# Prefix matrices by groups of chunks, the back stage by halves, and a dummy TensorE product with each link of the own chunks' chain

### Which function is being tuned?

```python
x = x + attn_a(norm(x))   # RWKV-like scan: state = k*v + exp(decay)*state
x = x + ffn(norm(x))      # 8 experts, 128 -> 512 -> 128, gated, all of them used
x = x + attn_b(norm(x))
x = x + ffn(norm(x))      # the same weights
```

```python
def step(wkv, x):
    d, a, n, rk, v, r = x
    tmp = einsum('bhj,bhjk->bhk', a * n, wkv)
    wkv = d[..., None] * wkv - n[..., None] * tmp[:, :, None, :] + v[..., None] * rk[:, :, None, :]
    return wkv, einsum('bhij,bhj->bhi', wkv, r)
...
out = out + bonus                 # sum(r*rk) * 0.2 * v * bonus_mult
out = norm(out) * ln_g + ln_b
out = mlp(out * gate)             # 128 -> 153 -> 128
```

### What does the change do?

- One dummy product goes with each link of the own chunks' chain, between `turn_move` and `local_state`; `unfold` now waits for the previous `hop_copy`.
- The prefix matrices are spread in four groups of 8 chunks, each by 8 products of 64 columns, instead of four groups of two columns of every matrix, each by 2 products of 256 columns. The chain's first links wait for their own group. The two transposes ahead of it are two operations with waits of their own.
- The own part of the output (`local`) is transposed, scaled and added to the bonus ahead of the links (`later_own`); TensorE adds the rest onto it as it turns the output.
- The back stage, from `y0` to `back_add`, and the statistics and norm behind it, is done in two halves of 128 tokens.
- `TIMES`, `LEAD` and `WARM` have new values, so the order of the instructions changes in the whole program. The dummy products ahead of `spread` and `blocks` go, and those ahead of `back` become 30 and 10.

```diff
-IDLE = 0
-FILL = 0.2 * IDLE
+IDLE = 1
+FILL = 0.22 * IDLE
...
-        ("mid_T", 0): (14, None), ("mid_T", 1): (25, None), ("gate", 0): (2, None), ("spread", 0): (5, None), ("blocks",): (59, None),
-        ("back",): (57, None), ("back_T",): (10, None), ("o_hid",): (4, None), ("o_out",): (1, None), ("ffn", 4): (8, None),
-        ("route", 4): (3, None)}
+        ("mid_T", 0): (11, None), ("mid_T", 1): (27, None), ("gate", 0): (2, None), ("tok_low", 3): (2, None), ("back", 0): (30, None),
+        ("back", 1): (10, None), ("back_T", 0): (2, None), ("o_hid", 0): (2, None), ("o_out", 0): (1, None), ("o_out", 1): (2, None),
+        ("ffn", 4): (9, None), ("route", 4): (3, None)}
...
-            op("pe", "unfold", (c,), ("hop", c))
+            op("pe", "unfold", (c,), ("hop_copy", c - 1) if c else ("hop", c))
...
+def spread_of(u, c):
+    return 2 * (c // GROUP) + u
...
-    op("dve", "turned", (0,), ("cut",) + END_OF_PREFIX, gathered_by(*END_OF_PREFIX))
+    op("dve", "turned", (0,), ("cut",) + END_OF_PREFIX)
+    op("dve", "turned", (3,), gathered_by(*END_OF_PREFIX))
     for n in range(4):
         op("pe", "spread", (n,), ("turned", 0), ("picks",), takes=[(("spread", n), ("chain_in", n))])
         op("act", "chain_in", (n,), ("spread", n))
     for c in range(HALF):
         for u in (0, 1):
-            op("dve", "link_mul", (u, c), ("chain_in", 3), ("link", u, c - 1) if c else ("chain_start",))
+            op("dve", "link_mul", (u, c), ("chain_in", spread_of(u, c)) if c % GROUP == 0 else None, ("link", u, c - 1) if c else ("chain_start",), ("turned", 3), ("later_own",))
...
+    op("dve", "later_own", (), ("read", STEPS // READ - 1), ("bonus",), ("own_cum",))
+    op("dve", "turned", (2,), ("hop_copy", NC - 2), ("turned", 1))
...
-    op("dve", "y0", (), ("joined",), ("read", STEPS // READ - 1))
-    op("dve", "through", (), ("y0",))
-    op("dve", "back_out", (), ("through",), ("bonus",), ("own_cum",))
     op("act", "gelu_table", (1,), ("stitch_copy",), ("own_gate",))
-    op("pe", "back_turn", (), ("back_out",), takes=[(("back",), ("back_norm", 0))])
-    turn("back", 0, ("back_turn",))
-    op("pe", "back_T", (0,), ("back_norm", 0), takes=[(("back_T",), ("back_z",))])
-    op("act", "back_z", (), ("back_T", 0))
-    op("dve", "gated", (), ("back_z",))
-    op("pe", "o_hid", (), ("gated",), takes=[(("o_hid",), ("o_gelu",))])
-    op("act", "o_gelu", (), ("o_hid",), ("gelu_table", 1))
-    op("act", "exp_table_2", (), ("o_gelu",))
+    for i in range(TILES):
+        op("dve", "y0", (i,), ("joined",), ("read", STEPS // READ - 1), ("through", i - 1) if i else None)
+        op("dve", "through", (i,), ("y0", i))
+        op("dve", "back_out", (i,), ("through", i), ("later_own",))
+        op("pe", "back_turn", (i,), ("back_out", i), takes=[(("back", i), ("back_norm", i))])
+        op("dve", "back_stats", (i,), ("back_turn", i))
+        op("pool", "back_rstd", (i,), ("back_stats", i))
+        op("dve", "back_norm", (i,), ("back_rstd", i))
+        op("pe", "back_T", (i,), ("back_norm", i), takes=[(("back_T", i), ("back_z", i))])
+        op("act", "back_z", (i,), ("back_T", i))
+        op("dve", "gated", (i,), ("back_z", i))
+        op("pe", "o_hid", (i,), ("gated", i), takes=[(("o_hid", i), ("o_gelu", i))])
+        op("act", "o_gelu", (i,), ("o_hid", i), ("gelu_table", 1))
+        op("pe", "o_out", (i,), ("o_gelu", i), takes=[(("o_out", i), ("back_add", i))])
+        op("dve", "back_add", (i,), ("o_out", i))
+    op("act", "exp_table_2", (), ("o_gelu", TILES - 1))
     op("act", "silu_table", (), ("exp", FFNS - 1))
-    op("pe", "o_out", (), ("o_gelu",), takes=[(("o_out",), ("back_add",))])
-    op("dve", "back_add", (), ("o_out",))
...
-                act.activation(chain[:, :, :, 2 * n:2 * n + 2].rearrange("p c i j -> p j i c"),
-                               bank("spread", n)[:].rearrange("p (j i c) -> p j i c", j=2, i=N), ACT.Copy).then_inc(S["chain_in"], 1)
+                first = GROUP * (n // 2) + HALF * (n % 2)
+                act.activation(chain[:, first:first + GROUP, :, 0:N].rearrange("p c i j -> p j i c"),
+                               bank("spread", n)[:].rearrange("p (j i c) -> p j i c", j=N, i=N), ACT.Copy).then_inc(S["chain_in"], 1)
...
             def unfold(c):
+                if c:
+                    pe.wait_ge(*done("hop_copy", c - 1))
                 turn_move(c)
+                for _ in range(IDLE):
+                    mm(bank("hops", (c + 1) % 2)[:, 2 * TOK - P:], ident[:], ident[:])
                 if c < NC - 2:
                     local_state(c + 1)
...
-                mm(dst[:, 0:TOK], pick[:, 2 * n, :], fin_T)
-                mm(dst[:, TOK:2 * TOK], pick[:, 2 * n + 1, :], fin_T).then_inc(S["spread"], 1)
+                first = GROUP * (n // 2) + HALF * (n % 2)
+                for j in range(N):
+                    ins = mm(dst[:, N * GROUP * j:N * GROUP * (j + 1)], pick[:, j, :], fin_T.rearrange("p (i c) -> p i c", c=NC)[:, :, first:first + GROUP])
+                ins.then_inc(S["spread"], 1)
...
+            def back_turn(i):
+                pe.wait_ge(*done("back_out", i))
+                dst = take("back", i)[:, 0:C]
+                pe.wait_ge(*done("later_own"))
+                mm(dst, tile(bonus, i), ident[:], stop=False)
+                mm(dst, tile(o_ch, i), ident[:], start=False).then_inc(S["back_turn"], 1)
...
+            def o_hid(i):
+                pe.wait_ge(*done("gated", i))
+                dst = take("o_hid", i)
+                mm(dst[:, 0:P], pack[:, OW1_AT:OW1_AT + P], tile(o_lane, i))
+                mm(dst[0:ER, P:2 * P], pack[:, OW1_AT + P:OW1_AT + EH], tile(o_lane, i)).then_inc(S["o_hid"], 1)
+            def o_out(i):
+                pe.wait_ge(*done("o_gelu", i))
+                dst = take("o_out", i)[:, 0:C]
+                mm(dst, tile(hid[:, 1, :], i), w2(3), stop=False)
+                mm(dst, tile(hid[0:97, 3, :], i), pack[0:97, O2R_AT:O2R_AT + C], start=False).then_inc(S["o_out"], 1)
...
+                if c % GROUP == 0:
+                    dve.wait_ge(*done("chain_in", spread_of(u, c)))
                 if c == 0:
-                    dve.wait_ge(*done("chain_in", 3))
-                    dve.wait_ge(*done("turned", 0))
+                    dve.wait_ge(*done("turned", 3))
                     dve.wait_ge(*done("chain_start"))
+                    dve.wait_ge(*done("later_own"))
...
+            def first_read(i):
+                dve.wait_ge(*done("joined"))
+                dve.wait_ge(*done("read", STEPS // READ - 1))
+                if i:
+                    dve.wait_ge(*done("through", i - 1))
+                r = own_reads[:, HS * i:HS * (i + 1), :].rearrange("p s (h k) -> p s h k", h=HL)
+                for n in range(HS):
+                    step.inc(dve.tensor_tensor(big[:, n].rearrange("p (h j k) -> p h j k", h=HL, j=N), w0.rearrange("p j (h k) -> p h j k", h=HL),
+                                               r[:, n].unsqueeze(2).broadcast_to((P, HL, N, N)), ALU.mult))
+                step.wait()
+                dve.tensor_reduce(y0[:, i], big[:].rearrange("p s (x k) -> p (s x) k", k=N), AX_X, ALU.add).then_inc(S["y0"], 1)
+            def through(i):
+                dve.wait_ge(*done("y0", i))
+                trans = ring[:, HS * i:HS * (i + 1), :].rearrange("p s (x i m) -> p (s x) i m", i=N, m=M2)[:, :, :, 0:N]
+                step.inc(dve.tensor_tensor(big.rearrange("p s (x i j) -> p (s x) i j", i=N, j=N), trans,
+                                           y0[:, i].rearrange("p (x j) -> p x j", j=N).unsqueeze(2).broadcast_to((P, HS * HL, N, N)), ALU.mult))
+                step.wait()
+                dve.tensor_reduce(tile(o_lane, i), big.rearrange("p s (x j) -> p (s x) j", j=N), AX_X, ALU.add).then_inc(S["through"], 1)
+            def back_out(i):
+                dve.wait_ge(*done("through", i))
+                dve.wait_ge(*done("own_cum"))
+                step.inc(dve.transpose(tile(o_ch, i), tile(o_lane, i)))
+                step.wait()
+                dve.tensor_tensor(steps(tile(o_ch, i)), steps(tile(o_ch, i)), own_cum[:, HS * i:HS * (i + 1), :], ALU.mult).then_inc(S["back_out"], 1)
...
+                step.inc(dve.transpose(o_ch[:], local[:]))
                 step.wait()
                 step.inc(dve.tensor_tensor(steps(o_ch[:]), steps(o_ch[:]), own_cum[:], ALU.mult))
                 step.wait()
-                dve.tensor_tensor(o_ch[:], o_ch[:], bonus[:], ALU.add).then_inc(S["back_out"], 1)
-            def gated():
-                dve.wait_ge(*done("back_z"))
+                dve.tensor_tensor(bonus[:], bonus[:], o_ch[:], ALU.add).then_inc(S["later_own"], 1)
```

More of the change, by code:

```diff
@@ L48 @@
 QS = T // TOK
+HS = STEPS // TILES
 OWN_PASS = 1
@@ L105 @@
          ("r", 1): 0.84, ("r", 2): 1.05, "mid_T": 0.44, "mid_out": 1.06, "ffn_T": 0.44, "route": 0.49, "bias_sum": 1.5, "front_T": 0.44,
```

(132 more changed lines are left out.)

61 lines of the change are left out of this document (19 added, 42 removed), and 7 rows, old and new, of the table LEAD.

### What did one profiled run look like?

The page is one execution under the profiler, slowest core; times in us unless marked ns, Lnnn a source line. Parts: engine busy times, 40 slices in busy tenths (PEclk is TensorE's granted clock), DMA queues, the critical chain, the costliest instruction groups (busy, mean ns, idle before and its releaser), DMA issues. The chain is left out here.

```text
span 344.0 us, 6748 instructions; the slowest of 8 cores (341.0 to 344.0 us)
## 1 busy us (share of the span) xinstructions
PE 326.5 (95%) x2473; PEld 313.5 (91%) x2473; DVE 244.7 (71%) x630; ACT 153.0 (44%) x283; POOL 139.4 (41%) x199
## 2 busy tenths in 40 slices
PE   8898899999999999999999999979989999789996
PEld 8688799999999999999998999869989999589996
DVE  3688867444436999899999998968973978244433
ACT  0961326325579477953277534382114020352220
POOL 3296992000111376665343369976960000100000
PEclk9999899999999999999999999695558999999999
DMA  6995000000000000000000000000000000000000
GB/s 156 320 328 209 3 0 3 3 0 2 0 2 0 2 3 0 3 0 3 0 2 0 3 1 2 0 3 0 1 2 0 0 3 2 0 2 0 2 0 17
DMA packets 3776, 9.24 MB, mean 27 GB/s; under 512 B 672, under 2 KB 1312, under 8 KB 3616
## 3 DMA queue, kind: packets, MB, share of 16 engines
q1 hardware_dynamic: 3456, 8.54, 7.8%
q10 hardware_dynamic: 288, 0.28, 0.3%
HBM read 8.69 MB, written 0.13 MB: 26 GB/s over the span
## 5 line engine op out<-in xcount | busy, mean ns | idle before, releaser
L1258 PE MATMUL bank<-z_hi,w_lo 128*128 128x256 f32 x320 | 99.5, 311 | 0.7 <-DVE h_buf L1679 0.4
L1258 PE MATMUL bank<-z_lo,w_hi 128*128 128x256 f32 x320 | 90.5, 283 | 0.0
L1258 PE MATMUL bank<-z_hi,w_hi 128*128 128x256 f32 x320 | 90.3, 282 | 0.0
L1258 PE MATMUL bank<-w_down,h_buf 128*128 128x128 f32 x640 | 83.6, 275 | 0.0
L1110 ACT ACTIVATE s_buf<-bank 128x512 f32<-128x512 f32 x80 | 47.5, 598 | 81.0 <-PE bank L1258 80.3
L1679 DVE TENSOR_TENSOR h_buf<-s_buf,bank 128x512 f32<-128x512 f32 x80 | 54.6, 682 | 37.7 <-PE bank L1258 31.8
L1258 PEld LDWEIGHTS bank<-w_down,h_buf 128*128 128x128 f32 x640 | 77.7, 191 | 0.0
L1258 PEld LDWEIGHTS bank<-z_hi,w_lo 128*128 128x128 f32 x320 | 61.3, 192 | 1.7 <-issue 0.6
L1258 PEld LDWEIGHTS bank<-z_hi,w_hi 128*128 128x128 f32 x320 | 61.4, 192 | 0.3
L1258 PEld LDWEIGHTS bank<-z_lo,w_hi 128*128 128x128 f32 x320 | 60.8, 190 | 0.0
L1258 PE MATMUL bank<-ident 128*128 128x128 f32 x430 | 55.3, 290 | 1.6 <-POOL early L921 1.6
(11 more groups left out here) (239 smaller groups left out, 520.9 us busy)
## 6 DMA issues: line engine op xcount, KB each, us to landing
ring<-in_gate_up SPq DMA_DIRECT2D x4, 512.0 KB, 8.6
w_down<-in_down SPq DMA_DIRECT2D x8, 256.0 KB, 10.9
pack<-in_pack SPq DMA_DIRECT2D x1, 1164.5 KB, 17.8
lanes<-in_gate_up SPq DMA_DIRECT2D x2, 512.0 KB, 11.8
x<-in_x SPq DMA_DIRECT2D x4, 128.0 KB, 4.8
fields<-in_gate_up SPq DMA_DIRECT2D x1, 512.0 KB, 14.0
work<-in_gate_up SPq DMA_DIRECT2D x1, 512.0 KB, 15.8
keep<-in_mask SPq DMA_DIRECT2D x1, 384.0 KB, 18.0
```

Source lines behind the costliest of these rows:

```text
L1258: return pe.matmul(dst, lhs, rhs, start=start, stop=stop, **kw)
```

### How fast was the old version?

| | us |
|---|---|
| median of 3 runs | 345.4 (345.28 to 345.77) |
| profiled execution | 346.05, its span 344.0 (slowest of 8 cores, 341.0 to 344.0) |
| PE busy | 326.5 (95%) |
| VectorE (DVE) busy | 244.7 (71%) |
| ScalarE (ACT) busy | 153.0 (44%) |
| GpSimd (POOL) busy | 139.4 (41%) |

### What was predicted before the run?

The prediction took TensorE as the bound up to the last front pass, then from about 215 us a chain of short dependent work. Gains of 1.5 + 2.5 + 3.0 = 7.0 us gave 338.4 us, range 335.0 to 342.0.

### What happened to the run time?

Run time went up by 1.9%.

The changed kernel takes 352.4 us (median; 351.1 to 353.1) against 345.6 us for the kernel before: the ratio is 1.0193, with a 95% interval of 1.0158 to 1.0228. It is slower by 6.8 us, where 338.4 us were forecast. All times are from executions in which neither die ran at a lower clock than the other; the kernel with the old spreading alone had none, and is read from the cores of its profiled execution that kept their clock.

What follows compares the result with a forecast made beforehand.

Steps and rivals of the forecast that it cites:

- The own chain is hidden behind the prefix steps.: Own chunks' chain: runs behind VectorE's and GpSimd's prefix steps; only the last front pass is on the path.
- A link with the dummy takes 0.90 us.: Own chunks' chain: eight products a link at 0.11 us each, full clock, 0.90 us, against 1.2 us now.
- The clock holds.: Own chunks' chain: dummies keep TensorE's clock full; the last front pass, 3.25 us before, gives back about 1.5 us.
- The spreading gains 2.5 us.: Spreading: 64 products take 3.5 us; second link 2.2 us earlier, split transposes 0.6 us more; counted as 2.5 us.
- The case of a TensorE at half clock: Dummies fail or TensorE idles before spreading: second link at 7 + 1.4 us, expert order 3 us; about 347 us; slower 0.04.
- The back stage gains 3 us.: First reading product to last token turn, 23.7 us: two 0.42 us additions go, half-column steps save 2.8, 0.8 taken back.

### Why was the prediction wrong?

The forecast was 338.4 us; the changed kernel takes 352.4 us, where the kernel before takes 345.6.

**The main cause is the order of the own chunks' links on TensorE: the change put `unfold` ahead of the `hop` of its number in 17 of 30 links, which made the chain late for the work that waits for it.** With each `unfold` put back behind its `hop`, and nothing else altered, the changed kernel took 345.9 us, the time of the kernel before (ratio 0.9987, 0.9956 to 1.0019). The order costs this much only together with the work that the change added on TensorE: with the order left as it was, and both the dummies and the small spreading products taken out, the kernel took 346.3 us. In the order of the change a link takes 2.1 us at half clock (two in 4.2 us), in the plain order 1.73 us, in the kernel before 1.3 us. The medians of the cores say where the 5.9 us between the two orders lie. The prefix steps end 2.9 us later (255.7 against 252.8). In the mean of the cores (2.7 us) this is made up of 0.9 us that the last front pass's results come later, its tokens being turned by TensorE 1.1 us after they are ready, behind links; 1.3 us from GpSimd's last expansion, which waits for a hop, as a small operation of VectorE (0.18 us by itself) does not end before that expansion and takes 1.46 us; and 0.5 us from a copy on ScalarE that stands behind a late hop copy. The spreading starts 2.1 us behind the last prefix step instead of 0.5, as TensorE is still at a link: another 1.4 us on the second chain's start. And the state reaches the own tokens 4.9 us behind the last link instead of 3.3, as the last links stand ahead of the stitching: 1.6 us.

The Trainium skill, "TensorE: Matmul & The Clock Gate", section "Architectural detail: the array is 16× 32×32, not 1× 128×128", says that the queues of ScalarE and VectorE are strictly first in, first out. The traces agree: in the kernel before with dummies added, VectorE stood idle for 4.92 us ahead of one transpose that waited for the own chain, while the rest of the last prefix step, whose operand it had itself made before, stood behind it.

Step by step:

- **"The own chain is hidden behind the prefix steps."** This is the step that failed. It was read off the kernel before, where the chain ended at 252 us and the prefix steps at 254 us, so 2 us of slack, and was not asked again for the changed chain. With the links at 2.1 us, the chain held up the last front pass, GpSimd's expansion and the spreading, and ended at 280.6 us, 2 us behind the last link of the prefix matrices, in the way of the stitching. It was not the five links behind the spreading as such: with the links in order they stood there too, and the chain ended at 275.7 us, 0.5 us behind the last link of the prefix matrices (core 4).
- **A link with the dummy takes 0.90 us.** The price of the products was right: in the kernel before with only the dummies added, links took 0.90 us at full clock and 1.73 us at half. It left out the order. It also compared 0.90 us at full clock with 1.2 us at half: at full clock a link of the kernel before took 0.87 us. In the changed kernel two links at full clock took 2.45 us, because a hop waits for a copy and then for an unfold that is not its own need.
- **The clock holds.** Only in part. In the kernel before it was at half from 216 to 223 us, back at full, and at half again from 233 to 260. The change took away the first dip, and the last front pass's eight product instructions took 1.99 us instead of 3.25. The clock still fell at 233 us, and stayed at half until 284. The 1.3 us gained were lost ahead of them: the tokens of the last front pass were normed 2.8 us later in the median core (219.1 against 216.3), still 2.3 us later with the dummies taken out and 2.6 with the links in order, so this lies with the new order of the other instructions.
- **The spreading gains 2.5 us.** It was priced at 0.11 us a product; 64 product instructions took 13.75 us, 0.215 us each, as the clock was at half. With the dummies out, the small products cost 1.2 us at the start of the second chain and 1.2 us of pause at its ninth link against the old form (12.5 us of links instead of 11.3). The case of a TensorE at half clock was in the prediction as its rival, at 347 us; it had the start of the links right (8.4 us behind that of the spreading, measured 8.1), but not the own chain that came late.
- **The back stage gains 3 us.** It gained 1.2 us in the median core (24.8 us before, 23.6 after) and 0.3 us on the slowest, where the clock fell again for 3 us. The forecast took 2.8 us from steps on half the columns; they run one half behind the other. VectorE's part was 11.9 us against 11.75: two halves of the reading product take 2 x 1.43 us instead of 2.50, two halves of its reduction 2 x 1.22 instead of 2.29, and the first half's output and statistics (about 1.1 us) run ahead of the second half's.

A full clock in the own chain did not help: with three dummies a link it stayed full to 255 us, and the kernel took 354.6 us. Nor did the half clock have to cost the time: with the links in order it was at half from 233 to 280 us, and the kernel took 345.9 us. The dummies and the small products made the late chain worse, and taking out either, without touching the order, gave back about 4 us (348.1 us without the dummies). Both together gave 6.1 us, as TensorE then came free in time in spite of the order. Whether the dummies pay once the links are in order was not tried, nor the new order of the links alone in the kernel before.

With the links in order, still nothing is left of the forecast 7 us: the state still reaches the own tokens 1.2 us later than before, by the pause in the links and a stitching at half clock, and the back stage gives just that back.

### What carries over to other kernels?

A chain that is hidden by little does not stay so by itself; before giving it work, compare its new length with its slack, and ask what waits for it on the way and not only at its end. Here a link at half clock went from 1.3 us to 2.1 and the whole loss was there, with 2 us of slack; at 1.73 us, with the last links under the second chain, nothing was lost. When a change to a scheduler's dependency lets an instruction become ready together with the critical one, look at the order that comes out, link by link, and at which in-order queues of the other engines wait for that chain. Smaller products do not make a spreading finer for free: each took 0.11 us at full clock and 0.215 at half, for 8 columns as for 128.

### What did the runs show of the hardware?

- A product instruction with a 128x128 stationary operand took 0.11 us at full clock for 8 to 136 columns (a link of eight in 0.90 us) and 0.215 us at half for 8 to 136 (a link of eight in 1.73 us) and for 64 (64 of them in 13.75 us). The Trainium skill, "TensorE: Matmul & The Clock Gate", section "LDWEIGHTS (loading the stationary operand)", gives the load in ns as the columns of the stationary operand over 1.2, so 107 ns for 128. The full-clock rows come near it (13.34 us for 118, 113 ns each); at half clock the loads of the spreading took 13.79 us for 64, 215 ns each.
- TensorE busy without a gap did not mean full clock: with eight product instructions a link and no idle time the clock granted stayed at 1.2 GHz (kernel with the links in order, 234 to 252 us, first row), while with three dummies a link and idle time (busy 18.29 of 22 us, second row) it was 2.4 GHz:

```profile
234.00:252.00 18.00, 18.00 (x85) 18.00 (x85) 17.10 (x44) 3.56 (x12) 16.32 (x23) 0.50 0.01 1
...
233.00:255.00 22.00, 18.29 (x149) 16.88 (x147) 21.03 (x50) 4.02 (x13) 18.50 (x25) 1.00 0.00 1
```

- 64 spreading instructions of 64 columns, back to back for 13.75 us, ran at half clock throughout.
- A TENSOR_SCALAR of VectorE on 128x32 numbers took 0.18 us, and up to 2.29 us when GpSimd ran a 128x1024 TENSOR_TENSOR: on all eight cores of the changed kernel it ended about 0.04 us behind that one, while VectorE's TENSOR_REDUCE just ahead of it took its usual 0.4 us.
